# Attention with a mixture of experts: score products on 32-row bands, two-bank pairs for the row maximum

**Profiler page.** One profiled execution on the slowest core, in us unless ns is written; L12 is line 12 of the kernel. 1 busy time (PEld: TensorE's weight loads), 2 busy tenths in 40 slices (PEclk: granted clock), 3 DMA queues, 4 the chain that ended last, 5 costly groups with the idle time before them and its releaser, 6 DMA issues.

```text
span 798.4 us, 9955 instructions
## 1 busy us (share of the span) xinstructions
PE 620.7 (78%) x3474; PEld 383.2 (48%) x3474; DVE 469.0 (59%) x904; ACT 397.8 (50%) x781; POOL 225.2 (28%) x218
## 2 busy tenths in 40 slices
PE   3859986101499999999999999999999821109996
PEld 2534543000255555895569755985579510004542
DVE  6989894100388888418871599328851510108885
ACT  2742752010266677737675476647683410006675
POOL 9746147777100001000020002000010477771000
PEclk9987997555599999999999999999999955558999
DMA  4862442111021025113241124122421331111103
GB/s 99 303 226 96 165 136 71 53 53 50 14 56 39 21 66 140 35 34 88 73 109 36 41 79 122 34 66 59 131 52 34 83 80 51 49 36 30 30 7 102
DMA packets 59563, 60.91 MB, mean 76 GB/s; under 512 B 9541, under 2 KB 44357, under 8 KB 59514
## 3 DMA queue, kind: packets, MB, share of 16 engines
q1 hardware_dynamic: 53722, 46.49, 20.4%
q0 software_dynamic: 5792, 13.79, 5.7%
HBM read 33.87 MB, written 25.18 MB: 74 GB/s over the span
## 4 chain that ended last, share of the span: by engine, by line
PE 66%; another core or an unknown queue 18%; DVE 12%; ACT 2%; issue 2%; DMA 0%; ACTq 0%; DVEq 0%
PE bD L910 16%; PE bPV L947 15%; PE bA L934 13%; PE bD L1040 9%; DVE nmax L737 5%; PE bA L1028 2%; PE bA L1032 2%; PE bA L1029 2%; PE bD L956 2%; PE bA L918 2%; ACT probs L596 1%; DVE xe L677 1%; DVE nmhl L742 1%; DVE hid L685 1%
## 5 line engine op out<-in xcount | busy, mean ns | idle before, releaser
L737 DVE TENSOR_REDUCE nmax<-bD 128x1 f32<-128x512 f32 x512 | 339.2, 687 | 177.8 <-remote 114.7
L596 ACT ACTIVATE probs<-bA 128x512 f32<-128x512 f32 x512 | 265.1, 600 | 160.8 <-PE bA L934 78.6
L910 PE MATMUL bD<-K,Q 128*128 128x512 f32 x512 | 210.1, 452 | 87.8 <-issue 45.0
L910 PEld LDWEIGHTS bD<-K,Q 128*128 128x128 f32 x512 | 99.6, 197 | 198.3 <-DVE nmax L737 124.9
L934 PE MATMUL bA<-Q,K 128*128 128x512 f32 x512 | 164.6, 404 | 9.0 <-ACT nmT L579 8.5
L947 PE MATMUL bPV<-probs,v_aug 128*32 128x512 f32 x1024 | 140.7, 622 | 0.5 <-ACT probs L596 0.5
L934 PEld LDWEIGHTS bA<-Q,K 128*128 128x128 f32 x512 | 98.9, 194 | 31.3 <-ACT nmT L579 9.7
L510 POOL TENSOR_TENSOR wfc_hi<-wfc,ones 128x512 fp32r<-128x512 f32 x8 | 10.3, 1287 | 358.5 <-DMA pjb<-in_pjb 358.5
L1040 PE MATMUL bD<-wpj,hid 128*128 128x128 f32 x640 | 73.4, 275 | 0.0
L1040 PEld LDWEIGHTS bD<-wpj,hid 128*128 128x128 f32 x640 | 72.4, 192 | 0.0
L502 POOL DMA_INDIRECT slot_x<-xn_all,put_i x64 | 62.3, 974 | 19.4 <-issue 19.4
(11 more groups left out here) (105 smaller groups left out, 467.5 us busy)
## 6 DMA issues: line engine op xcount, KB each, us to landing
slot_x<-hid POOLq DMA_DIRECT2D x10, 512.0 KB, 3.6
xe<-slot_x SPq DMA_DIRECT2D x8, 640.0 KB, 4.7
slot_y<-ye SPq DMA_DIRECT2D x8, 640.0 KB, 3.7
q_parts<-hid SPq DMA_DIRECT2D x8, 512.0 KB
k_parts<-hid SPq DMA_DIRECT2D x8, 512.0 KB
Q<-q_parts SPq DMA_DIRECT2D x32, 128.0 KB
K<-k_parts SPq DMA_DIRECT2D x64, 64.0 KB
Q<-q_parts SPq DMA_DIRECT2D x64, 64.0 KB
```

Source lines behind the costliest of these rows:

```text
L596: nc.scalar.activation(probs[:, (g % 2) * 4 + h, :], bA[h][:], ACT.Exp, scale=SCALE).then_inc(s_exp, 1)
L737: nc.vector.tensor_reduce(nmax[q][:, k, head:head + 1], bank()[:], AX.X, ALU.max, negate=True).then_inc(s_dd, 1)
L910: done(nc.tensor.matmul(free()[:], Q[u][:, s // 2, k * P:(k + 1) * P], K[u][:, s, :], start=True, stop=True))
```

**Timings so far.**

| | us |
|---|---|
| median of 3 runs | 799.83 |
| lowest, highest | 798.76, 801.29 |
| the profiled execution, time | 800.18 |
| the profiled execution, span | 798.4 |

**Reference program.**

```python
xn = layernorm(x)
q, k, v = (xn @ w.T + b for each of q, k, v)              # 16 heads of 8
scores = einsum('bthd,bshd->bhts', q, k) * 8 ** -0.5
scores = where(xn[:, :, 0] != 0, scores, -inf)            # mask on keys
attn = softmax(scores) @ v
logits = xn @ gate_w; top 2 of 8 experts, capacity 1280, softmax of the two
h = gelu(x_expert @ c_fc + fc_bias); y = h @ c_proj + proj_bias
out = x + (attn @ wo.T + bo) + combine(y)
```

**Change tried.** Each head gets a band of 32 partitions: 24 rows of parts, the mask's row, two rows of the maximum, and padding. Four heads share one Q tile. The product for the maximum reads 25 rows, the transposed one 27, each at partition 32 x head. The order of products for the maximum becomes block by block of queries for four heads, two heads into a pair of banks, with one reduction of 2 x 512 to two columns. The PSUM banks become three `bX`, two pairs `bD`, and `bPV`, and `bX` is handed round by one counter to transposed products, maxima and experts. The stacks in DRAM are laid out in bands, padded by GpSimd's transfers; a load of a quad is 5 transfers (11 before). The value product follows one group behind (two before), `v_aug` is doubled, the lead is 8. In the front, moments of the next batch are computed ahead, and ScalarE no longer copies xn.

```diff
-LEAD = 6
+LEAD = 8
+QUAD = 4
+STRIP = P // QUAD
+ROW_MASK = 3 * DH
+ROW_MAX = ROW_MASK + 1
+NR_MAX, NR_EXP = ROW_MASK + 1, ROW_MASK + 3
...
+        q_rows = nc.dram_tensor("q_rows", [B, H, STRIP, T], F32, kind="Internal").ap()
+        k_rows = nc.dram_tensor("k_rows", [B, H, STRIP, T], F32, kind="Internal").ap()
...
-        Q = [sb(f"Q{u}", [P, UH // 2, T], F32R) for u in range(UNITS)]
+        Q = [sb(f"Q{u}", [P, 2, T], F32R) for u in range(UNITS)]
...
-        bA = [ps(f"bA{n}") for n in range(4)]
-        bD = [ps(f"bD{n}") for n in range(3)]
+        bX = [ps(f"bX{n}") for n in range(3)]
+        bD = [ps(f"bD{n}", (P, 2, 512)) for n in range(2)]
         bPV = ps("bPV")
...
+                for w, stack in ((0, q_rows), (1, k_rows)):
+                    three = stack[b, :, 0:ROW_MASK, :].rearrange("h (c r) t -> h c (r t)", r=3)
+                    sp.dma_start(three[:, :, 0:2 * T], parts[w, q].rearrange("p s t -> p (s t)")).then_inc(s_wr[b], 16)
+                    sp.dma_start(three[:, :, 2 * T:3 * T], parts[w, q][:, HI[w], :]).then_inc(s_wr[b], 16)
...
+                sp.dma_start(Q[u][:, q, :].bitcast(F32), q_rows[b, h0:h0 + QUAD].rearrange("h r t -> (h r) t")
+                             ).then_inc(s_load[u][q], 16)
+                for h in range(QUAD):
+                    sp.dma_start(K[u][STRIP * h:STRIP * (h + 1), QUAD * q + h, :].bitcast(F32), k_rows[b, h0 + h]
                                  ).then_inc(s_load[u][q], 16)
...
+            for stack, r0, r1, src in ((every_q, ROW_MASK, ROW_MAX, row_ones), (every_q, ROW_MAX, STRIP, row_zeros),
+                                       (every_k, ROW_MAX, NR_EXP, row_ones), (every_k, NR_EXP, STRIP, row_zeros)):
+                pool.dma_start(stack[:, r0:r1, :], src[:, None, :].to_broadcast([P, r1 - r0, T])).then_inc(s_rows, 16)
...
+                q, k = (s // TT) % 2, s % TT
+                for pair in range(2):
                     take()
-                    nc.vector.tensor_reduce(nmax[q][:, k, head:head + 1], bank()[:], AX.X, ALU.max, negate=True
+                    nc.vector.tensor_reduce(nmax[q][:, k, 2 * pair:2 * pair + 2], bank()[:], AX.X, ALU.max, negate=True
                                             ).then_inc(s_dd, 1)
...
             def free():
 
-                wait(pe, s_dd, d.value(-2))
-                return bD[d.since % 3]
+                wait(pe, s_dd, d.value(-1))
+                return bD[d.value() % 2]
...
+            def next_x():
+
+                wait(pe, s_xd, x.value(-2))
+                return bX[x.value() % 3]
+
+            def filled(ins):
+                ins.then_inc(s_x, 1)
+                x.step()
+
+            def scores_for_max(b, u, s, pair):
+
+                q, k = s // TT, s % TT
+                if k == 0 and pair == 0:
                     pe.wait_ge(s_load[u][q], b * (LOAD_DMAS * 16) + LOAD_DMAS * 16)
-                for k in range(first, first + n):
-                    done(nc.tensor.matmul(free()[:], Q[u][:, s // 2, k * P:(k + 1) * P], K[u][:, s, :], start=True, stop=True))
-
-            def maxima(m, q, n=None):
+                to = free()
+                for n in range(2):
+                    h = 2 * pair + n
+                    rows_used = slice(STRIP * h, STRIP * h + NR_MAX)
+                    last = nc.tensor.matmul(to[:, n, :], Q[u][rows_used, q, k * P:(k + 1) * P], K[u][rows_used, QUAD * q + h, :],
+                                            start=True, stop=True)
+                done(last)
...
+            def scores(b, g, h):
 
                 u, q, j = g // GROUPS, (g % GROUPS) // 4, g % 4
...
-                    nc.tensor.matmul(bA[h][:], K[u][:, 4 * q + h, j * P:(j + 1) * P], Q[u][:, 2 * q + h // 2, :],
-                                     start=True, stop=True).then_inc(s_st, 1)
+                if j == 0 and h == 0:
+                    pe.wait_ge(s_nq[q], (b * UNITS + u) * (MAX_DMAS * 16) + MAX_DMAS * 16)
+                rows_used = slice(STRIP * h, STRIP * h + NR_EXP)
+                filled(nc.tensor.matmul(next_x()[:], K[u][rows_used, QUAD * q + h, j * P:(j + 1) * P], Q[u][rows_used, q, :],
+                                        start=True, stop=True))
+                if h == QUAD - 1:
+                    exp_done[b * GB + g] = x.value()
...
+                if g % 4 == 1 and not (last and g // 4 == 3):
+                    maxima(b * HALVES + g // 4 + 1, (g // 4 + 1) % 2)
+                scores(b, g, 0)
+                ahead(0)
+                scores(b, g, 1)
+                ahead(1)
+                scores(b, g, 2)
+                if g > 0:
+                    with_v(b, g - 1)
                 elif not first:
-                    with_v(b - 1, GB - 2 + g)
-                if new_maxima:
-                    maxima(b * HALVES + g // 4 + 1, (g // 4 + 1) % 2, b * GB + g)
-                ahead(2, 1)
-                scores(b, g, 0, 2, new_maxima, last)
-                ahead(3, 1)
-                scores(b, g, 2, 2, new_maxima, last)
+                    with_v(b - 1, GB - 1)
...
+                scores(b, g, 3)
```

More of the change, by code:

```diff
@@ L60 @@
 COMBINED_BY_POOL = 2
[L61 to L67, removed]
+N_CONST, N_LATER = 8, 3
+WR_DMAS, LOAD_DMAS, MAX_DMAS = 4, 5, 4
+ZERO_DMAS, ROW_DMAS = 10, 4
+D_FIRST = (LEAD + 4) * 2
+D_TURN = GB * 2 + 4
 D_EXPERTS = 2 * 2 * NCH
-assert D_TURN % 3 == 0 and D_EXPERTS % 3 == 0
+assert D_FIRST % 2 == 0 and D_TURN % 2 == 0 and D_EXPERTS % 2 == 0
 D_EXPERTS_FROM = D_FIRST + EXPERTS_FROM * D_TURN + D_TURN
@@ L83, in value, with x_filled, maxima_taken @@
         return self.count + k
+def x_filled(b, g):
+    n = b * GB + g
+    experts_before = sum(n > (turn + 1) * GB + 3 for turn in range(EXPERTS_FROM, EXPERTS_TO))
+    return 1 + 4 * (n + 1) + (n + 3) // 4 + 2 * HC * NCH * experts_before
+def maxima_taken(m):
+    return x_filled(0, 4 * (m - 1)) + 1 if m else 1
 BETWEEN = [("rows", 0), ("rows", 1), ("results", 0), ("rows", 2), ("results", 1), ("results", 2)]
@@ L123, in build @@
         K = [sb(f"K{u}", [P, UH, T], F32R) for u in range(UNITS)]
-        Q = [sb(f"Q{u}", [P, UH // 2, T], F32R) for u in range(UNITS)]
-        zeros4 = sb("zeros4", [4, 2, T], F32R)
+        Q = [sb(f"Q{u}", [P, 2, T], F32R) for u in range(UNITS)]
         probs = sb("probs", [P, 8, T])
-        v_aug = sb("v_aug", [P, TT, H, 32])
+        v_aug = [sb(f"v_aug{q}", [P, TT, H, 32]) for q in range(2)]
         nmax = [sb(f"nmax{q}", [P, TT, 4]) for q in range(2)]
@@ L148, in build @@
                  for w in range(2) for q in range(2)}
-        xst = [xe[:, TT * q:TT * (q + 1), :] for q in range(2)]
         xT = [ye[:, TT * q:TT * (q + 1), :].rearrange("p n c -> p (n c)") for q in range(2)]
-        tail = probs[0:5, 0:2, :]
+        row_ones, row_zeros = probs[:, 0, :], probs[:, 1, :]
         scan, rank = (wfc[q][:].rearrange("p (n e) -> p n e", e=E) for q in range(2))
@@ L158, in build @@
         mv = [sb(f"mv{q}", [P, TT, 2]) for q in range(2)]
-        var = [sb(f"var{q}", [P, TT]) for q in range(2)]
+        eps = sb("eps", [P, 1])
         std = [sb(f"std{q}", [P, TT]) for q in range(2)]
@@ L185, in build @@
         s_fill = sem("s_fill")
+        s_padded = sem("s_padded")
+        s_ones = sem("s_ones")
         s_rows = sem("s_rows")
-        s_xin = [sem("s_xin0"), sem("s_xin1")]
+        s_xin = [sem(f"s_xin{b}") for b in range(B)]
         s_var = sem("s_var")
+        s_eps = sem("s_eps")
         s_std = sem("s_std")
@@ L191, in build @@
         s_tp = sem("s_tp")
-        s_copy = sem("s_copy")
         s_bo = sem("s_bo")
@@ L200, in build @@
         s_mask = sem("s_mask")
-        s_wr = [sem("s_wr0"), sem("s_wr1")]
+        s_wm = [sem("s_wm0"), sem("s_wm1")]
+        s_wr = [sem(f"s_wr{b}") for b in range(B)]
         s_prefix = sem("s_prefix")
@@ L287, in _ @@
             sp.dma_start(bo_s[:], bo.to_broadcast([P, C])).then_inc(s_const, 16)
-            sp.dma_start(tail, tail_d).then_inc(s_later, 16)
+            for b in range(2, B):
+                load_x(b)
             for t, src in ((prefix, prefix_d), (keys, keys_d), (wo_s, wo)):
@@ new lines, in max_rows @@
+            def max_rows(u, q, m):
+                sp.wait_ge(s_xd, maxima_taken(m))
+                for h in range(QUAD):
+                    at = STRIP * h + ROW_MAX
+                    sp.dma_start(Q[u][at:at + 2, q, :].bitcast(F32), nmT[q][2 * h:2 * h + 2, :].bitcast(F32)
+                                 ).then_inc(s_nq[q], 16)
+            for b in range(3):
+                write_stacks(b, b % 2)
+            sp.wait_ge(s_rows, ROW_DMAS * 16)
+            sp.wait_ge(s_padded, UNITS)
@@ L352, in _ @@
+            load_quad(0, 0, 0)
+            for b in range(3, 6):
+                write_stacks(b, b % 2)
+            load_quad(0, 0, 1)
+            for b in range(6, B):
+                write_stacks(b, b % 2)
+                load_quad(0, 1, b % 2)
+            for q in range(2):
                 max_rows(0, q, q)
-            for q in range(2):
```

(149 more changed lines are left out.)

233 lines of the change are left out of this document (81 added, 152 removed).

**After the run.** New time over old: 1.050, so slower.

The change made the kernel slower: 838.81 us (median of 10 runs, 836.70 to 845.67) against 799.52 us in the same comparison, a ratio of 1.050 (95% interval 1.047 to 1.053). The prediction was 764 us. The profiled execution spans 837.4 us against 798.4, 39.0 us more.

The account below looks back on a forecast made before the run. TensorE was taken to bound the loop at 3.23 us per group, then VectorE, 2.88 with hand-overs. Saving 42 us, with 5 saved and 5 to 10 lost in front, was netted as 36: 800 - 36 = 764 us, range 738 to 796.

Parts of the forecast that it names:

- central step: In the loop over 128 groups: score products on different row bands overlap, costing 1.1 to 1.4 us instead of 1.84.
- neighbouring score products on different 32-row bands overlap: In the loop, TensorE's score products take 1.1 to 1.4 us instead of 1.84, so it needs about 2.5 to 2.7.
- VectorE would then set the pace: In the loop, VectorE binds at 2.44 + 0.27 = 2.7 us per group, 2.88 with hand-overs.
- the saving holds for about 120 groups, 42 us: In the loop outside the experts and indirect transfers, 0.35 us saved per group in about 120 groups, 42 us.
- The strongest counter-case of the prediction: TensorE granted 1.2 GHz in over half of the groups, about 3.6 us each, longer front: 815 us; slower by over 0.3%, chance 0.13.
- the front would cost about as much as it saves: In the front, prefetched moments may save 5 us; more bytes in the stacks and padding of DRAM rows may cost 5 to 10.

**Why the prediction was wrong.**

The prediction was 764 us (738 to 796), the time 838.81. Its central step holds at the full clock and fails elsewhere, one term was mis-sized, and one was missing. The kernel became slower because the one gain, 16.3 us in the groups between the experts, was set against three losses of the same size each: some 16 us in the front, 16.6 us in the experts' stages and 16.6 us at the end, of which 13.6 us went with the granted clock; 6.0 us of smaller losses came on top.

**That neighbouring score products on different 32-row bands overlap: right.** Between experts, where the granted clock is 1.00, sixteen groups fell from 53.4 us (mean of three turns) to 48.0: 3.34 to 3.00 us per group, a saving of 0.34 where 0.35 was forecast. With the same kernel's score products widened to all 128 partitions the turn went back to 52.8 us. The reduction of two banks took 1,218 ns, against an estimate of 1.22 us. That VectorE would then set the pace is only half right: in plain groups the chain runs through the value products of 1.00 us, two steps of score products of 0.48 and 0.50 with an exponential of 0.59 between them, and gives 2.6 us per group; VectorE is on it, with two reductions of together 2.37 us, where the small products of a batch delay its buffers.

**That the saving holds for about 120 groups, 42 us: wrong, and this is the main cause of the miss.** It held for the 48 groups between the experts (16.3 us) and for some before them. Of the others, those up to the first experts gained 1.9 us in all (245.3 us from the first value product to the first experts, 247.2 before), and the stretch from the last gather lost 16.6 us. So the groups gave 1.6 us instead of 42, which is 40 of the 75 us of the miss.

The reason is the granted clock. TensorE idles at the end of the front and in the long stretches of indirect transfers, and falls to 1.2 GHz there, before as after. Before, it was at 1.00 again when the first groups ran, busy 36.50 of 36.50 us. With 25 and 27 rows per product it stayed at 0.50 in the first nine groups, busy 35.98 of 37.50 us, at 4.06 us per group (start us, us):

```profile
100.25 1.93 PE L964 MATMUL bPV<-probs,v_aug 128*32 128x512 f32 x8
104.31 1.94 PE L964 MATMUL bPV<-probs,v_aug 128*32 128x512 f32 x8
```

Behind the gathers it stayed at 0.50 for 35 us of the loop, where the kernel before was at 1.00 from 725 us on (after, then before, columns as in the table by stage):

```profile
740.00:775.00 35.00, 32.43 (x133) 9.24 (x134) 20.31 (x23) 18.37 (x35) 4.50 (x4) 0.50 0.11 32
```

```profile
725.00:775.00 50.00, 50.00 (x284) 26.97 (x283) 44.26 (x79) 34.90 (x69) 0.00 (x0) 1.00 0.10 24
```

And the last groups have no products for the maximum; there it fell to 0.50 again. Chain of waits in these last groups, after and then before (start us, us, what):

```profile
807.34 1.87 PE bPV L964 x8
809.21 0.77 PE bX L948 x3
809.98 0.59 ACT probs L596
810.57 0.04 issue
810.62 0.79 PE bX L948
811.40 1.87 PE bPV L964 x8
```

```profile
781.12 0.99 PE bPV L947 x8
782.12 1.12 PE bA L934 x4
783.24 0.99 PE bPV L947 x8
```

4.06 us per group (811.40 - 807.34) where it was 2.12 (783.24 - 781.12). From the last gather to the end the kernel took 104.9 us instead of 88.3, at a mean clock of 0.65 instead of 0.91. With the products of the last two batches widened to all 128 partitions, and nothing else changed, that stretch took 91.3 us at 0.91: 13.6 of its 16.6 us went with the clock. With all score products widened the kernel took 843.81 us, and its first groups were granted 0.98 although TensorE was busy a smaller share of them, 36.28 of 39.80 us. So it is the narrow products, not the waits, that went with the low clock. That did not help the first groups, as full products do not overlap: they took 247.8 us to the first experts.

The strongest counter-case of the prediction had named a lower clock from fewer rows and more idle time, at 3.6 us per group and 815 us, but a slower kernel as a whole was given a chance of only 0.13, and the sum took the full clock for all 120 groups. The Trainium skill, page "TensorE: Matmul & The Clock Gate", section "What's actually happening", says that the clock is set by how busy the engine has been. By the profile's busy time this trace differs, as 35.98 of 37.50 us busy was granted 0.50, and the measurement decides.

**That the front would cost about as much as it saves (5 us saved, 5 to 10 lost): mis-sized.** The first product for a maximum started at 68.9 us instead of 49.6, and GpSimd's scatters, during which the loop hardly advances (five groups in 80.6 us), 16.1 us later. Of the 19.3 us by which that first product is late, 8.1 go back to the third part of the stacks: each batch writes 1.5 MB in four transfers instead of 1 MB in two (a small row of the mask apart), and ScalarE waits 24.4 us in total until it may overwrite their source. With that part written for two batches of eight alone, the wait was 11.5 us, the first product started at 60.8 us, and the kernel took 832.05 us. Another 5.6 us stand at the very start, where TensorE's first product of the front begins at 17.2 us instead of 11.6. It waits for VectorE's first four normalising operations, and GpSimd's clearing of K, which stood at the start of the kernel before, now runs beside them, behind the issue of the padding (start us, us; after, then before):

```profile
7.83 9.21 DVE L673 TENSOR_SCALAR xn_all<-acc,mv,rstd 128x128 f32<-128x128 f32 x4
9.41 6.98 POOL L413 MEMSET K<- 128x4096 f32 x2
```

```profile
8.20 3.29 DVE L677 TENSOR_SCALAR xe<-acc,mv,rstd 128x128 f32<-128x128 f32 x4
```

The four take 9.21 us instead of 3.29 (1.11 in the next step) and end 0.65 us after the clearing (17.04 against 16.39). With seven eighths of the padding moved out of the front the clearing ended at 15.45, the four operations at 16.10, and the first product for a maximum started 1.0 us earlier; the total did not fall (842.21 us), but there the first transfers of maxima wait for the moved padding. That the clearing holds VectorE up is read from these times; no run moved it alone. The remaining 5.6 us of the 19.3, and whether the moments computed ahead saved anything, stay open.

**The experts' stages: missing from the sum.** The prediction took them as unchanged. Making three single banks into two pairs left two buffers for the tokens and results, where only half of each pair is used; each stage grew from 34.5 to 38.6 us, 16.6 us in four. With the pairs split into four single banks in these stages alone they took 35.4 us. The other 0.9 us is not accounted for.

**The sum itself.** Three smaller slips did not decide the outcome. 42 us, with 5 saved and 5 to 10 lost in the front, gives 37 to 42 net and not 36. VectorE's work beside the reductions was taken as 0.27 us per group; its busy 53.47 of 60 us gives 0.21. And a group of 3.23 us with score products of 1.1 to 1.4 us in place of 1.84 is 2.5 to 2.8 us for TensorE, not 2.5 to 2.7.

In sum, by instants of the two traces: 16.3 us gained between experts; 16.1 lost in the front, 16.6 in the experts, 16.6 at the end, 4.6 between the scatters and the first experts, where four more groups than before were still to do, the first at the low clock, and 1.4 in small pieces. That is 39.0 us.

**What to carry to other kernels.**

Here packing products onto row bands gained time only while the full clock was granted (48.0 us for 16 groups instead of 53.4); check the granted clock where the loop starts after an idle stretch and where part of the work falls away, and price those groups at 1.2 GHz. Follow a change of the PSUM layout into every stage that shares the banks, and a change of a DRAM layout into the transfers that hold a source buffer. Don't put banded and full products in turn: here it was slower than either alone. Where a step of a front is moved later, look at what it now runs beside.

**What the runs showed of the hardware that was not expected.**

- TensorE busy 35.98 of 37.50 us with products of 25 and 27 rows was granted 0.50, and products over 128 rows, busy 36.28 of 39.80 us, 0.98. The narrow products kept the full clock once they had it (1.00 in 300 to 340 us), with the products for the maximum among them; without these it fell within the last groups. It rose under narrow products too, after times that varied: 37 us after the first value product in the kernel after, 16 us in the execution with single banks in the experts. Why, stays open.
- With banded pairs and full products in turn, each step from one to the other took 0.43 us at the full clock, against 0.23 between full products. With only the transposed products widened the kernel took 878.05 us, 16 groups 57.9 us instead of 48.0 (all banded) or 52.8 (all full).
- Four normalising operations of VectorE that take 1.11 us in a later step took 9.21 us beside GpSimd's clearing of K, and ended 0.65 us after it; in the run with the padding moved, 8.16 us, and again 0.65 us after it.
